# Four cross-attention layers on eight cores: a planner's order worked out anew, with the last tile's normalisation behind the last products

## The chip, the cores and the metric

The kernel runs on one Trainium2 chip, on 8 of its cores, with one batch element on each core and no exchange between them. The metric is the device time of the slowest core, in microseconds (us). A core has TensorE (PE, matmuls), VectorE (DVE), ScalarE (ACT), GpSimd (POOL) and SyncE (SP), which here issues nearly all DMAs. Each engine works through its own queue in order and waits on semaphores for the others.

## The reference

Four layers, each a cross-attention of 112 queries to 375 context tokens, with 20 heads of 16 channels (320 in all), an output projection, a bias and a residual. The layers differ in how the context tokens are divided and what is added; cut to what matters:

```python
# layer 0: four softmaxes over parts of the tokens (77 text, 4, 4, the rest), outputs added
out = sdpa(q, k_txt, v_txt) + sdpa(q, k_obj, v_obj) + sdpa(q, k_oth, v_oth) + sdpa(q, k_ip, v_ip)
# layer 1: 367 text tokens, and 8 more whose scores get a mask from boxes
out = sdpa(q, k, v) + sdpa(q, k_ip, v_ip, mask=ip_mask)
# layer 2: two softmaxes over 77 and 298 tokens, outputs added
out = attend(q, k, v) + attend(q, k_ip, v_ip)
# layer 3: 371 tokens, and 4 whose scores get a semantic term
p_t = softmax(q @ k_t.T * scale)                       # 20 heads x 112 x 371
qsem = l2norm(p_t @ text)                              # text: 371 x 512
p_ip = softmax(q @ k_ip.T * scale + 0.5 * qsem @ l2norm(ip).T) * spatial_mask
out = p_t @ v_t + p_ip @ v_ip
# each layer: x = out @ W_out + b_out + x
```

## The kernel before, in words

The program is written out step by step, and a planner in the file decides in which order each engine does its steps. A step is a triple (kind, layer, number) on one engine. `make_plan` lists all steps with an assumed duration and the steps that they follow; `Plan.order` (line 241 on) works out for each step the longest way to the end, adds a hand-tuned number from the table `AHEAD` (line 212) for its kind and number, and then fills the engines: of the steps that could begin within `SLACK` of the earliest, the one with the longest way goes next. The result, `ORDER`, is a list for each engine, and the engine's block walks through it. The planner's durations are used for the order alone; the semaphores take care of what has to wait.

The steps that the change and the prediction's steps touch (l is the layer, g one of the 5 groups of 4 heads, c one of the 3 chunks of 128 tokens, k = 3g + c):

- `kv`: pieces of the key (K), value (V, VT) and small projections on PE into two PSUM banks `pieces` (lines 909 to 965); `kc` copies a finished piece out on ACT, `kl` makes the low part of a key tile on DVE.
- `kp` (line 827, 829): on SP, transfers that rearrange the keys of layers 1 to 3 from `k_parts` to `k_packed`. They start when `kc` and `kl` of the key tile are done.
- `W`, `WO`, `WQ` on SP: transfers of weights. SP issues in order, so the weights of layer 2 follow the packed keys and the output weights of layer 1.
- `wh` on ACT copies a landed weight tile to reduced precision (`parts`, 128x1280), `wl` on POOL makes the rest of it in four subtractions (line 1772). `wh 2` and `wh 3` are layer 2's two value weights, `L2_v` and `L2_vip`.
- `qs`, `qc`, `qd`, `ks`, `kcp`: selection of query and (in layer 0) key rows by matmuls and their copies. `kcp` is on DVE for even and on ACT for odd pairs.
- `s` (line 1021): scores of one head on PE, by queries; `mx` (line 1493): their maxima on DVE; `M` (line 1039): the maxima of a group transposed on PE; `mc`, `md`: copied beside the packed queries on ACT.
- `b` (line 1069): scores of group g, chunk c, by tokens, on PE; `e` (line 1349): their exponential on ACT, the probabilities. A `b` waits for the `e` two tiles before it, whose bank it uses.
- `pv` (lines 1086, 1092): probabilities times values for an output tile: groups 0 and 1, groups 2 and 3, and group 4 are the three tiles. `oc`: its copies to SBUF on ACT (`o_both`, `o_raw`). `nm` (function `normalize`, lines 1508 to 1530): the division by the sums on DVE, for the first two tiles of layers 0 to 2 finished by `nq` on POOL.
- `SS`, `sc`, `s1`, `s2`, `s3`, `P`, `pc`: scores, softmax and transposition of the small sets of tokens; `y` (line 1115): the output projection; `r` (line 1627): bias and residual.
- layer 3 alone, for the norm of `p_t @ text`: `ph` copies a probability tile at half size on ACT, `p2` doubles the rest of it (line 699, POOL, for group 4 on DVE), `g` (lines 1151, 1154) multiplies the tile with the tokens' gram matrix on PE, `z` (line 1618) multiplies the result with the probabilities on DVE, `zs` (lines 706, 708) adds the three tiles of a group, `N` (line 1195) sums over columns on PE. `n1` (line 1586) needs the last `N`, and behind it come a square root, an exponential, `P` and the last projection `ys` (line 1137). `H`: the heads' transposes on PE ahead of `n1`. `ip2`: two short instructions on DVE.

The last tile's `nm 3 2` waits for `oc 3 2`, and the third projection `y 3 2` waits for it. In the order before, DVE does it directly ahead of the last three `z`.

## Time and profile before

| | |
|---|---|
| time of 3 runs | 202.79, 200.83, 199.97 us; median 200.83 |
| profiled execution | 200.46 us, span of the slowest core (core 3) 198.5 us |
| spans of the cores | 192.6 to 198.5 us |
| PE busy | 182.5 us (92%), 1637 matmuls |
| DVE busy | 115.2 us (58%), 324 instructions |
| ACT busy | 110.1 us (55%), 270 instructions |
| POOL busy | 73.3 us (37%), 119 instructions |
| chain that ended last | PE 56%, DMA 11%, POOL 8%, SP's queue 8%, DVE 8%, no known wait 5%, ACT 2% |

The span runs from the first to the last instruction of a core; the time of an execution is a little longer than the slowest core's span. The chain is followed back from the last instruction: at each step to what released it, or to the instruction ahead of it on its engine. More than half of it is matmuls, so PE leads for most of the time; at the start DMAs lead, between layers 0 and 1 SP's issues, and in the last 35 us POOL and DVE. Busy times of PE are modelled at their ends, so a matmul's start is the surer number, and the time between two starts shows what a group of matmuls takes up. The granted clock is given as a share of full speed (1.00 is 2.4 GHz, 0.50 is 1.2 GHz).

### The profile page before, as it was taken

How to read it: one execution, taken by the hardware profiler on the slowest of the kernel's cores; microseconds unless marked ns; L12 is line 12 of the kernel's file. 1: busy time of each engine (PE TensorE's matmuls, PEld its weight loads, DVE VectorE, ACT ScalarE, POOL GpSimd, SP SyncE). 2: the span in 40 equal slices, each digit the busy share in tenths (PEclk: the TensorE clock that was granted, in tenths of full speed). 3: DMA queues.
4: the chain of work that ended last, by engine and by line, in shares of the span. 5: the costliest groups of instructions: out<-in, count | busy, mean ns of one | idle time of the engine just before them, and what ended most of it. 6: DMA issues, size and time to landing. Idle time of an engine off the chain costs nothing.

```text
span 198.5 us, 4546 instructions; the slowest of 8 cores (192.6 to 198.5 us)
## 1 busy us (share of the span) xinstructions
PE 182.5 (92%) x1637; PEld 158.2 (80%) x1637; DVE 115.2 (58%) x324; ACT 110.1 (55%) x270; POOL 73.3 (37%) x119
## 2 busy tenths in 40 slices
PE   0699979997999999979999999999999999999993
PEld 0488758676989975768889999999899689788882
DVE  6201368768457226647662488664528975499851
ACT  2406537678751066578733598855148998671040
POOL 8993007018762001476101515033000589980000
PEclk9999999999699999988999999999999999999965
DMA  6999899359823936970292450670040000000001
GB/s 169 235 305 298 224 262 355 117 144 292 270 87 92 221 89 140 250 290 3 70 162 63 109 193 0 132 143 23 5 94 3 0 0 3 3 3 0 0 0 29
DMA packets 12337, 24.23 MB, mean 122 GB/s; under 512 B 2480, under 2 KB 4892, under 8 KB 12316
## 3 DMA queue, kind: packets, MB, share of 16 engines
q1 hardware_dynamic: 12156, 23.93, 43.2%
q0 software_dynamic: 160, 0.02, 1.0%
q8 instruction: 13, 0.21, 0.5%
q14 instruction: 8, 0.07, 0.1%
HBM read 19.41 MB, written 0.14 MB: 98 GB/s over the span
## 4 chain that ended last, share of the span: by engine, by line
PE 56%; DMA 11%; POOL 8%; SPq 8%; DVE 8%; issue 5%; ACT 2%; DVEq 0%; POOLq 0%
PE pieces L909 15%; PE scores L1021 7%; PE scores_t L1069 6%; PE o_acc L1092 5%; DMA boxes<-in_boxes 5%; DMA weights<-in_L_v 4%; POOL weights L699 3%; DMA constants<-in_constants 3%; SPq L827 2%; PE pieces L913 2%; PE misc L965 2%; PE pieces L924 2%; SPq L805 2%; SPq L829 2%; PE o_acc L1086 1%
## 5 line engine op out<-in xcount | busy, mean ns | idle before, releaser
L1493 DVE TENSOR_REDUCE neg_max<-scores 112x1 fp32r<-112x77 f32 (+2 forms) x120 | 44.2, 409 | 22.9 <-PE scores L1021 21.7
L1349 ACT ACTIVATE probs<-scores_t 128x448 f32<-128x448 f32 (+3 forms) x60 | 31.4, 537 | 6.0 <-PE scores_t L1069 5.8
L1021 PE MATMUL scores<-k_packed,q_packed 114*112 114x368 f32 (+2 forms) x80 | 29.6, 385 | 1.3 <-DVE k_packed L1487 1.1
L1772 POOL TENSOR_TENSOR parts<-weights,parts 128x320 fp32r<-128x320 f32 x24 | 20.2, 873 | 23.2 <-ACT parts L1254 23.2
L1069 PE MATMUL scores_t<-q_packed,k_packed 114*128 114x224 f32 (+3 forms) x120 | 23.7, 293 | 1.8 <-ACT probs L1349 1.7
L1069 PEld LDWEIGHTS scores_t<-q_packed,k_packed 114*128 114x128 f32 (+3 forms) x120 | 20.2, 192 | 3.9 <-ACT probs L1349 2.0
L909 PE MATMUL pieces<-parts,ctx_parts 128*128 128x320 f32 (+4 forms) x120 | 21.8, 316 | 0.0
L699 POOL TENSOR_TENSOR weights<-probs,parts 128x448 f32<-128x448 f32 (+1 forms) x12 | 13.5, 1151 | 19.4 <-ACT parts L1254 19.4
L913 PE MATMUL pieces<-ctx,weights 128*128 128x298 f32 (+1 forms) x40 | 14.0, 477 | 6.8 <-DMA weights<-in_L_kip 6.8
L1021 PEld LDWEIGHTS scores<-k_packed,q_packed 114*112 114x112 f32 x80 | 13.7, 175 | 6.7 <-issue 2.1
L909 PEld LDWEIGHTS pieces<-parts,ctx_parts 128*128 128x128 f32 (+4 forms) x120 | 17.8, 181 | 0.2 <-issue 0.2
L909 PE MATMUL pieces<-ctx_parts,parts 128*128 128x368 f32 (+1 forms) x72 | 16.4, 357 | 0.0
L1092 PE MATMUL o_acc<-probs,v 128*32 128x112 f32 (+3 forms) x480 | 15.5, 271 | 0.0
L1254 ACT ACTIVATE q_packed<-scores_t 50x224 fp32r<-50x224 f32 x40 | 13.7, 351 | 3.2 <-PE scores_t L980 2.1
L1151 PE MATMUL pieces<-parts,gram 128*128 128x448 f32 (+3 forms) x42 | 14.7, 378 | 0.4 <-issue 0.4
L1254 ACT ACTIVATE q_packed<-misc 2x224 fp32r<-2x224 f32 x40 | 13.8, 346 | 2.0 <-PE misc L1039 1.3
L913 PEld LDWEIGHTS pieces<-ctx,weights 128*128 128x128 f32 x40 | 7.9, 218 | 8.4 <-issue 6.8
L1092 PEld LDWEIGHTS o_acc<-probs,v 128*32 128x32 f32 (+3 forms) x480 | 12.5, 115 | 1.6 <-issue 1.6
L909 PEld LDWEIGHTS pieces<-ctx_parts,parts 128*128 128x128 f32 x72 | 12.6, 201 | 0.3 <-issue 0.3
L1643 DVE TENSOR_TENSOR q_parts<-misc,q_parts 128x336 fp32r<-128x336 f32 x4 | 2.0, 507 | 17.4 <-ACT q_parts L1254 17.4
L1618 DVE TENSOR_TENSOR weights<-pieces,weights 128x448 f32<-128x448 f32 (+1 forms) x14 | 8.5, 621 | 5.0 <-PE pieces L1151 3.3
L1719 POOL TENSOR_TENSOR small_k_heads<-small_k,constants 128x128 f32<-128x128 f32 (+3 forms) x6 | 1.7, 298 | 25.0 <-ACT small_v L1254 17.1
(194 smaller groups left out, 362.0 us busy)
## 6 DMA issues: line engine op xcount, KB each, us to landing
k_packed<-k_parts SPq DMA_DIRECT2D x18, 188.0 KB, 4.2
weights<-in_L_k SPq DMA_DIRECT2D x8, 320.0 KB, 6.8
weights<-in_L_v SPq DMA_DIRECT2D x8, 320.0 KB, 9.2
weights<-in_S_k SPq DMA_DIRECT2D x8, 320.0 KB, 9.7
weights<-in_S_v SPq DMA_DIRECT2D x8, 320.0 KB, 9.1
wq<-in_L_q SPq DMA_DIRECT2D x4, 480.0 KB, 5.7
ctx<-in_ctx SPq DMA_DIRECT2D x4, 375.0 KB, 11.3
weights<-in_L_kip SPq DMA_DIRECT2D x4, 320.0 KB, 4.4
```

The lines of the kernel that those rows point to most:

```text
L699: e.tensor_tensor(P2[g % 2][0:r, i, :], PT[(GROUPS * 3 + g) % 4][0:r, i, :], PTS[0:r, g % 2, i, :], ALU.subtract).then_inc(p_double[g in D ...
L909: last = mm(out, left, right, start=(k == 0 and n == 0), stop=(k == NCK - 1 and n == 2))
L913: last = mm(dst[:, t0:m], key_channels(w, k, i), ct[:, k, t0:m], start=(k == 0), stop=(k == NCK - 1))
L1021: mm(SB_[0:SQ, h % 2, 0:n], QP[0:XROWS, u, half, :], KP[l % 2][0:XROWS, u, 0:n], start=True, stop=True).then_inc(s_ready, 1)
L1069: last = mm(dst[:, t, :, :], KP[l % 2][0:XROWS, 2 * g + t, 128 * c:128 * c + r], QP[0:XROWS, 2 * g + t, :, :], start=True, stop=True)
L1092: last = mm(OT[32 * j:32 * j + 32, lo:lo + SQ], value_columns(VA[l % 2], c, GH * g + j)[0:r, :], PT[G % 4][0:r, c, j * SQ:(j + 1) * SQ], s ...
L1151: last = mm(dst[0:r, 0:GH * SQ], GM[0:rj, j, 128 * i:128 * i + r], PTS[0:rj, g % 2, j, :], start=start, stop=(stop and j > i))
L1254: return nc.scalar.activation(dst, src, ACT.Copy, scale=scale)
L1349: nc.scalar.activation(PT[G % 4][0:r, c, :], ST[0:r, n % 2, 0:GH * SQ], ACT.Exp, scale=SCALE).then_inc(exp_done, 1)
L1493: last = v.tensor_reduce(MX[:, h // GH, h % 2, h % GH // 2, s:s + 1], SB_[0:SQ, h % 2, t0:t1], AX.X, ALU.max, negate=True)
L1618: v.tensor_tensor(ZT[g % 2][0:r, i, :], gram_bank(k)[0:r, 0:GH * SQ], P2[g % 2][0:r, i, :], ALU.mult).then_inc(z_ready, 1)
L1772: last = g_.tensor_tensor(WS[:, l % 2, 1, k, :], W[:, SLOT[SPLIT[l]], k, :], WS[:, l % 2, 0, k, :], ALU.subtract)
```

## The change

Four things change, all in the planner's numbers: `SLACK` and the whole table `AHEAD` are new; a transfer of packed keys is planned at 2.2 us (first two key tiles) and 0.9 us (third) where it was 0.5; a column sum of the last group is planned at 0.8 us, as the others are, where it was 0.45; and the planner now lets the normalisation of layer 3's last tile follow the last three products `z`. (`normal` is the last `nm` that was added, in layer 3 at group 4 that of the last tile; a step's fourth entry is the list of steps that it follows.)

```diff
-SLACK = 0.132
+SLACK = 0.112
...
 AHEAD = {
-    ("M", 0): 327, ("M", 2): 2, ("M", 3): 12.5, ("N", 3): 20.5, ("P", 0): 330.5, ("SS", 1): -1, ("SS", 3): 27,
...
+    ("M", 1): 24, ("M", 2): 4.5, ("M", 3): 1.5, ("P", 0): 2, ("P", 1): -64.5, ("SS", 0): 1, ("SS", 1): -2,
...
                     add("SP", "kp", l, 3 * i + r, 1.3, [made[KPARTS[r]], past("kcp", l - 1, PAIRS - 1),
-                                                            past("b", l - 2, CHUNKS - 1)], 0.5, "kp")
+                                                            past("b", l - 2, CHUNKS - 1)], (2.2, 0.9)[i - 1], "kp")
...
-                add("DVE", "nm", l, n, us, [("oc", l, n), past("nq", l, n - 2), ("nq", l, n - 1) if TWO[l] and n == LAST else None])
+                normal = add("DVE", "nm", l, n, us, [("oc", l, n), past("nq", l, n - 2), ("nq", l, n - 1) if TWO[l] and n == LAST else None])
...
                         add("DVE", "z", l, k, us_dve(448), [("g", l, NT * g + 2), ("p2", l, k), ("N", l, g - 2)])
-                        add("PE", "N", l, g + i, 0.45, [("z", l, k), ("pv", l, LAST)])
+                        plan.steps[normal][3].append(("z", l, k))
+                        add("PE", "N", l, g + i, 0.8, [("z", l, k), ("pv", l, LAST)])
```

The steps are the same on every engine, and SP's order is the same too. PE, DVE, ACT and POOL get new orders throughout. Three places of them follow; line numbers after the change are 3 higher from the planner's `make_plan` on.

PE in layer 0, from the value products of head groups 0 and 1 on (`o_acc` are those products, `misc<-ident_r,neg_max` a step `M`, `scores_t` a step `b`, `misc<-small_k_heads,q_full` the step `SS`, `pieces<-small_rows` a value piece of the small tokens, `pieces<-ctx_parts` keys of layer 1). Before:

```order
L1092 MATMUL o_acc<-probs,v 32x112 x12
L1039 MATMUL misc<-ident_r,neg_max 66x112 x2
L1021 MATMUL scores<-k_packed,q_packed 112x368
L1069 MATMUL scores_t<-q_packed,k_packed 128x2x112 x2
L1069 MATMUL scores_t<-q_packed,k_packed 111x2x112 x2
L1039 MATMUL misc<-ident_r,neg_max 66x112 x2
L1069 MATMUL scores_t<-q_packed,k_packed 128x2x112 x4
L909 MATMUL pieces<-ctx_parts,parts 128x368 x6
```

And now:

```order
L1095 MATMUL o_acc<-probs,v 32x112 x12
L1072 MATMUL scores_t<-q_packed,k_packed 128x2x112 x2
L1054 MATMUL misc<-small_k_heads,q_full 112x64 x2
L1054 MATMUL misc<-small_k_heads,q_full 112x32
L1072 MATMUL scores_t<-q_packed,k_packed 111x2x112 x2
L1024 MATMUL scores<-k_packed,q_packed 112x368 x2
L945 MATMUL pieces<-small_rows,constants 80x160
L1042 MATMUL misc<-ident_r,neg_max 66x112 x2
L1024 MATMUL scores<-k_packed,q_packed 112x368
L1072 MATMUL scores_t<-q_packed,k_packed 128x2x112 x4
L1042 MATMUL misc<-ident_r,neg_max 66x112 x2
L1072 MATMUL scores_t<-q_packed,k_packed 111x2x112 x2
```

The small scores, two of the heads' scores and a value piece have moved behind the value products, and the third tile of group 3 (`b 0 11`) ahead of layer 1's keys.

ACT in layer 1, around the copy of the value weights (`parts<-weights`; `probs` is a step `e`, `q_packed<-misc` a copy of maxima). Before, from the second copy of group 1's maxima on:

```order
L1254 ACTIVATE q_packed<-misc 2x2x112
L1349 ACTIVATE probs<-scores_t 111x448
L1254 ACTIVATE parts<-weights 128x1280
L1349 ACTIVATE probs<-scores_t 128x448
L1254 ACTIVATE q_packed<-misc 2x2x112 x2
```

And now, from the copies of group 2's maxima on:

```order
L1257 ACTIVATE q_packed<-misc 2x2x112 x2
L1352 ACTIVATE probs<-scores_t 128x448
L1352 ACTIVATE probs<-scores_t 111x448
L1257 ACTIVATE small_v_heads<-pieces 80x160
L1352 ACTIVATE probs<-scores_t 128x448
L1257 ACTIVATE parts<-weights 128x1280 x2
L1352 ACTIVATE probs<-scores_t 128x448
```

The copy stood between the exponentials `e 1 2` and `e 1 3`; now it stands between `e 1 6` and `e 1 7`, and the copy of the second value weights, which came after `e 1 7`, directly behind it.

DVE at the end of layer 3 (`o_heads<-o_both` ends `nm 3 1`, `weights<-weights` is `zs 3 3`, `o_heads<-o_raw` ends `nm 3 2`, `weights<-pieces` and `weights<-misc` are the last three `z`, `sem_norm` begins `n1`). Before:

```order
L1528 TENSOR_TENSOR o_heads<-o_both,sums 128x112
L706 TENSOR_TENSOR weights<-weights 128x448
L708 TENSOR_TENSOR weights<-weights 115x448
L1513 STREAM_SHUFFLE sums<-o_raw 128x112
L1521 RECIPROCAL sums<-sums 128x112
L1528 TENSOR_TENSOR o_heads<-o_raw,sums 128x112
L1618 TENSOR_TENSOR weights<-pieces,weights 128x448 x2
L1618 TENSOR_TENSOR weights<-misc,weights 115x448
L1586 TENSOR_SCALAR sem_norm<-o_acc 112x20
```

And now:

```order
L1531 TENSOR_TENSOR o_heads<-o_both,sums 128x112
L1621 TENSOR_TENSOR weights<-pieces,weights 128x448 x2
L1621 TENSOR_TENSOR weights<-misc,weights 115x448
L1579 TENSOR_SCALAR ip_inv_norm<-ip_inv_norm 112x4
L1580 RECIPROCAL ip_inv_norm<-ip_inv_norm 112x4
L1516 STREAM_SHUFFLE sums<-o_raw 128x112
L1524 RECIPROCAL sums<-sums 128x112
L1531 TENSOR_TENSOR o_heads<-o_raw,sums 128x112
L1589 TENSOR_SCALAR sem_norm<-o_acc 112x20
```

The three instructions of `nm 3 2` have gone behind the three products, with `ip2` ahead of them, and `zs 3 3` has left this place for one ahead of the doubled probabilities of group 4. GpSimd, too, now does `zs 3 2` ahead of `p2 3 11`.

## Rows read from the trace of the kernel before

**Rows 1.** Busy time by stretch, core 3 (columns in the first line).

```profile
core 3: us, PE busy (x) PEld busy (x) DVE busy (x) ACT busy (x) POOL busy (x), PEclk, DMA share, GB/s
104.10:143.60 39.50, 39.50 (x409) 37.48 (x408) 23.35 (x72) 23.75 (x54) 10.07 (x16) 1.00 0.34 83
```

**Rows 2.** Timeline of PE, core 3, layer 0's scores (start, duration, [idle before <-releaser]).

```profile
27.37 0.42 PE L1021 MATMUL scores<-k_packed,q_packed 114*112 114x368 f32 x1 [1.07 <-DVE k_packed L1487]
27.63 0.86 PE L1001 MATMUL scores_t<-k_parts,k_packed 128*114 128x376 f32 x4
...
36.65 0.57 PE L1021 MATMUL scores<-k_packed,q_packed 114*112 114x368 f32 x1
37.35 0.68 PE L1069 MATMUL scores_t<-q_packed,k_packed 114*128 114x224 f32 x4
```

**Rows 3.** Timeline of PE, core 3, end of layer 0.

```profile
48.98 0.30 PE L1039 MATMUL misc<-ident_r,neg_max 112*66 112x112 f32 x2 [1.32 <-ACT q_packed L1254]
...
57.97 0.40 PE L1086 MATMUL o_acc<-probs,v_text 77*32 77x112 f32 x8
```

**Rows 4.** Timeline of PE, core 3, layer 1.

```profile
85.78 0.46 PE L1069 MATMUL scores_t<-q_packed,k_packed 114*111 114x224 f32 x2 [1.68 <-ACT probs L1349]
...
92.12 1.17 PE L913 MATMUL pieces<-ctx,weights 128*128 128x298 f32 x4
```

**Rows 5.** Timeline of ACT, core 3, end of layer 0.

```profile
46.83 0.45 ACT L1254 ACTIVATE o_both<-o_acc,quadrant_halves 128x224 f32<-128x224 f32 x1 [0.55 <-PE o_acc L1092]
...
47.73 0.35 ACT L1254 ACTIVATE q_packed<-misc 2x224 fp32r<-2x224 f32 x1
48.11 0.54 ACT L1349 ACTIVATE probs<-scores_t 128x448 f32<-128x448 f32 x1
```

**Rows 6.** Timeline of ACT, core 3, layer 1.

```profile
84.03 1.27 ACT L1254 ACTIVATE parts<-weights 128x1280 fp32r<-128x1280 f32 x1 [2.08 <-DMA weights<-in_L_v]
```

**Rows 7.** Busy time of PE and granted clock by stretch, core 3.

```profile
core 3: us, PE busy (x), PEclk, DMA share, GB/s
...
50.00:53.40 3.40, 3.40 (x15) 0.50 0.88 309
...
87.50:91.00 3.50, 3.50 (x50) 0.51 0.17 64
```

**Rows 8.** Timeline of PE, core 4, end of layer 0.

```profile
core 4 of [0, 1, 2, 3, 4, 5, 6, 7], span 192.7 us
...
46.83 0.30 PE L1039 MATMUL misc<-ident_r,neg_max 112*66 112x112 f32 x2 [1.32 <-ACT q_packed L1254]
...
54.63 0.40 PE L1086 MATMUL o_acc<-probs,v_text 77*32 77x112 f32 x8
```

**Rows 9.** Timeline of PE, core 4, layer 1.

```profile
82.30 0.47 PE L1069 MATMUL scores_t<-q_packed,k_packed 114*111 114x224 f32 x2 [1.53 <-ACT probs L1349]
...
87.04 0.42 PE L913 MATMUL pieces<-ctx,weights 128*128 128x298 f32 x1
```

**Rows 10.** SP's issues in layer 1, and the page's median to landing.

```profile
77.27 1.10 SPq L788 DMA_DIRECT2D weights<-in_L_vip  x2
...
weights<-in_L_vip SPq DMA_DIRECT2D x4, 320.0 KB, 9.2
```

**Rows 11.** Timeline of DVE, core 3, the last stage.

```profile
173.48 1.10 DVE L1511 TENSOR_TENSOR sums<-sums,sums_odd 128x112 f32<-128x112 f32 x1
...
182.19 0.28 DVE L1511 TENSOR_TENSOR sums<-sums,sums_odd 128x112 f32<-128x112 f32 x1
...
184.78 0.27 DVE L1513 STREAM_SHUFFLE sums<-o_raw 128x112 f32<-128x112 f32 x1
...
186.16 1.15 DVE L1618 TENSOR_TENSOR weights<-pieces,weights 128x448 f32<-128x448 f32 x2
...
189.46 0.18 DVE L1586 TENSOR_SCALAR sem_norm<-o_acc 112x20 f32<-112x20 f32 x1 [1.62 <-PE o_acc L1195]
```

**Rows 12.** Timeline of PE, core 3, the last stage.

```profile
172.66 0.92 PE L1195 MATMUL o_acc<-ones,weights 128*112 128x1 f32 x8 [0.40 <-ACT o_raw L1254]
...
181.63 0.44 PE L1151 MATMUL pieces<-parts,gram 128*128 128x448 f32 x1 [0.35 <-issue]
...
186.83 2.52 PE L1195 MATMUL o_acc<-ones,weights 128*112 128x1 f32 x24 [0.29 <-DVE weights L1618]
```

16 rows, old and new, of the table AHEAD are left out of this document.

## The prediction

> **What bounds the kernel now.** Four views, in this order. First the stretches of the time by engine: from 104.1 to 143.6 us, two of four layers, TensorE is busy without a gap [rows 1], so a new order of work has nothing to win there. Where TensorE is full, time is only gained where it waits. So the second view is TensorE's timeline, read for its idle times. On core 3, the slowest, three idle times of over 1 us stand between the first scores and the last stage: 1.07 us ahead of the first score [rows 2], 1.32 us in layer 0 ahead of the maxima of the last head group [rows 3], 1.68 us in layer 1 ahead of a probability tile [rows 4]. Third, ScalarE at these places: in layer 0 it waits for the value products of head groups 0 and 1, copies them out, and only then the exponential and the maxima that TensorE needs follow [rows 5]; in layer 1 it stands 2.08 us at `wh 2`, the copy of layer 2's value weights, whose transfer has not landed, with `e 1 3` queued behind it [rows 6].
>
> Fourth, the granted clock: after the wait in layer 0 and after that in layer 1 it is 0.50 and 0.51 on core 3 [rows 7], the lower of its two levels (1.2 instead of 2.4 GHz). Core 4 had idle times of 1.32 and 1.53 us at the same two places [rows 8, 9] and went on at full speed. That gives the price of a fall: from the maxima to the value products of the last tile core 3 takes 57.97 - 48.98 = 8.99 us and core 4 54.63 - 46.83 = 7.80, so 1.2 us [rows 3, 8]; from the probability tile to the next layer's keys 92.12 - 85.78 = 6.34 against 87.04 - 82.30 = 4.74, so 1.6 us [rows 4, 9]. Core 4's whole span is 192.7 us [rows 8], where core 3's is 198.5.
>
> **The change, part by part.** It alters numbers of the planner alone. Every engine runs the same steps as before, SyncE even in the same order, so no work is added or removed, and the transfers start as early as what releases them. The sum is made against the profiled execution (200.46 us; 198.5 of it is the span, 2.0 lies around it), which is 0.4 under the median of the runs, 200.83.
>
> *Start.* The first score and the even packed keys wait for VectorE's box mask [rows 2]. The second key selection moves ahead of that wait; two take 0.86 us [rows 2], one thus 0.4. Later a score is followed by a probability tile after 0.70 us, where 0.26 is what a score takes up [rows 2]; that wait is for the last packed keys on ScalarE, which now come ahead of the maxima's copies. That is another 0.4. Gain 0.8 (0 to 0.9).
>
> *Layer 0, last head groups.* The order of TensorE now puts `SS`, two scores, a value piece and a maxima step behind `pv 0 0`; ScalarE does `wh 0` ahead of the copies of `pv 0 0`. I walked both queues with the durations of these rows: an exponential is 0.54, a copy of maxima 0.35 [rows 5]. The copies now lie beside that work, but `b 0 9`, `b 0 10` and `b 0 11` then come up one after the other, each waiting for the exponential two tiles before it: about 0.65 + 0.3 + 0.5 us. So one wait of 1.32 becomes three that are together as long. I take a gain of 0 (from -0.5, if a copy more comes between, to 1.3, if all is hidden).
>
> *Clock in layer 0.* No wait of over a microsecond is left ahead of layer 1's keys, so I take the fall as gone: 1.2 (0 to 1.2).
>
> *Layer 1.* `wh 2` moves behind `e 1 6`, and `wh 3` (the image value weights) now directly behind `wh 2`. ScalarE would have been free for `wh 2` at 84.03 - 2.08 = 81.95 [rows 6]. Four exponentials (4 x 0.54), two copies of maxima (2 x 0.35) and a small one now come first, about 3.2 us: 85.1, when the weights (84.0) have landed. `wh 2` takes 1.27, so `wh 3` is ready at 86.4. Its transfer is issued in two halves from 77.27 on, the second about 0.5 later, and 9.2 us is the median to landing [rows 10]: 87.0. `wh 3` to 88.3, then `e 1 7` and two copies: 89.5. These wait for it on ScalarE: `e 1 7`, the maxima of group 3, `oc 1 0`, `e 1 8`; and TensorE's `M 1 4` and `b 1 9` wait for those. TensorE without its wait is at `b 1 5` at 85.78 - 1.68 = 84.1, and the work up to `M 1 4` is core 4's 4.74: 88.8. So 0.7 to 0.8 us of waiting is left of 1.68: gain 0.9 (0 to 1.7). All of this hangs on when layer 1's keys are done, since SyncE's transfers follow that; an earlier layer 0 shifts both sides alike.
>
> *Clock in layer 1.* With that wait halved I take the fall as gone: 1.6 (0 to 1.6). The Trainium skill speaks against this and the 1.2 above: TensorE: Matmul & The Clock Gate, section "A second HAM failure mode: psum-queue depth-cycling", tells of a kernel whose short pauses between groups of matmuls were enough to switch the clock. By it the two falls would stay although the waits are short, and the sum would lack 2.8 us; the rows here show the fall only behind waits of 1.3 us and more, and not on every core.
>
> *Layer 2.* Nothing to gain [rows 1]; a new order can only add. Value products of groups 2 and 3 now come ahead of the last three probability tiles; a walk of the queues finds no wait of TensorE, but some tenths more of switching. Cost 0.3 (0 to 1).
>
> *Tail.* VectorE is the busy engine there. Normalising the last tile (`nm 3 2`, 186.16 - 184.78 = 1.4 us [rows 11]) stands directly ahead of the last three products `z`; now it stands behind them, where VectorE waited 1.62 us for the column sums `N` [rows 11]. `zs 3 3` and the `z` before it come ahead of the doubled probabilities, `nm 3 0` behind `z 3 9`. What is late next is TensorE: ahead of the first `N` stand `g 3 14`, `N 3 3` and the heads' transposes, and of all idle time of TensorE in this stage only 0.40 + 0.35 + 0.29 = 1.0 us can go [rows 12]. The moved step is then itself on the path: about 1.4 us and two short instructions behind the last `z`, against the 1.62 that the column sums take, so a little of the gain is lost. I take 0.8 (0 to 1.0).
> One price in it is uncertain. An addition of `nm 3 0` took 1.10 us with GpSimd busy and 0.28 in `nm 3 1` with GpSimd idle [rows 11]; beside GpSimd's sums and last doubled tile I price it once again with that 0.82, as before. The Trainium skill (SBUF — State Buffer, "Who interferes with whom") says that a VectorE instruction with two SBUF inputs waits out a GpSimd instruction that reads SBUF. Three of `nm 3 0` have two, so by the rule up to 3 x 0.82 = 2.5 us, 1.6 more than in the sum.
>
> Sum: 0.8 + 0 + 1.2 + 0.9 + 1.6 - 0.3 + 0.8 = 5.0, and 200.46 - 5.0 = **195.5 us**.
>
> **Rivals.**
> *The clock still falls* at both places on the slowest core, since pauses remain (the skill's rule above): 195.5 + 1.2 + 1.6 = 198.3. For it: three waits in a row in layer 0, 0.8 us in layer 1, and eight cores of which one suffices. Against: core 4 kept its clock through two longer waits.
> *Layer 1's wait only changes its cause*: `wh 3` is now ahead of `e 1 7`, and if its weights land 0.9 us later than I put them, TensorE waits as long as before and falls: 195.5 + 0.9 + 1.6 = 198.0. For it: in that stretch `wh 2` already waited for its transfer; against: 9.2 us is a median of four.
> *The tail loses instead*: `nm 3 0` beside GpSimd costs 1.6 more, and the doubled probabilities, `nm 3 1` and the last `z` are queued behind it on VectorE: 195.5 + 1.6 = 197.1.
> *The change doesn't do what it says*: the waits come back elsewhere in the same size, as every AHEAD number is new: about 200.5.
> *Slower than before*: the clock, once down at the three waits of layer 0, stays down through the dense work that follows. Its place is the stretch of layer 1's keys and values, its price half its length; from 10 us on the 5.0 of the sum are gone, and 20 us give 205.5. Against it: both falls in dense work ended after 3.4 and 3.5 us [rows 7].
>
> **How the numbers follow.** A measurement of this kernel can tell about 2% from no change, so faster is under 196.8 and slower over 204.8. Chances: the forecast 0.46 (alone it spans 193.2 to 197.2, by the bounds of start, layer 1 and tail), the clock 0.20, the wait's new cause 0.13, the tail 0.06, nothing 0.05, slower 0.10. Under 196.8 lie 0.42 of the forecast and 0.08 of the near rivals: 0.50. Over 204.8 lies 0.08, the rest, 0.42, between. The range 192.8 to 200.6 leaves out the slower case and the edges of the others.
>
> **What would show it.** In the profile after: no granted clock of 0.5 between the first scores and the last stage on the slowest core, or the clock rival is right. ScalarE's idle time at the weight copies in layer 1 under 1 us, with the landing of the image value weights as what ends it. TensorE's idle times at `b 0 9` to `b 0 11` 0.3 to 0.7 each, and none of over 1 us in layers 1 and 2. In the tail VectorE goes from `nm 3 1` straight into three `z`, `nm 3 2` lies behind them, and the first of the last column sums follows the heads' transposes with no wait. It would be wrong if layers 2 and 3 up to the first gram product took longer than before: these I count at a loss of 0.3, and layer 2 alone is a fifth of the span.

## The result, and the profile of the changed kernel

| | before | changed |
|---|---|---|
| median of the runs taken side by side | 201.81 us (199.97 to 220.25, 4 runs) | 197.14 us (196.77 to 198.80, 4 runs) |
| ratio, with its 95% interval | 1 | 0.985 [0.980, 0.990] |
| profiled execution, span of its slowest core | 200.46, 198.5 us (core 3) | 196.77, 194.3 us (core 6) |
| spans of the cores | 192.6 to 198.5 us | 192.6 to 194.3 us |

The change gains 3.7 us from profiled execution to profiled execution (4.2 in the slowest span; 0.5 more lies around it), where 5.0 were forecast; 197.1 us is inside the range that was given, the gain smaller than its likeliest value. By the 2% that the prediction set as its measure this counts as no clear difference, though the ratio's interval lies clear of 1: the time is not under 196.8 us, to which 0.50 had been given. Ratios here set only executions near each kernel's fastest against each other, and the kernel before spreads over 3% with the mean clock of its slowest core (0.98 down to 0.95 in the last session), so its median of all runs (200.1 to 200.4 in the later sessions) gives larger differences than the ratios do; both are told.

The fastest core needs as long as before. What has gone is the spread: no core stands out any more. The page of the changed kernel shows one dip of the clock in its second fifth, and a chain that is mostly matmuls:

```profile
span 194.3 us, 4545 instructions; the slowest of 8 cores (192.6 to 194.3 us)
...
PEclk9999999999699999999999999999999999999968
...
PE 76%; SPq 11%; DMA 7%; DVE 2%; issue 1%; ACT 1%; DVEq 0%
```

At a few places of the two orders TensorE has done the same steps. The time from one such place to the next is taken from the starts in TensorE's timelines, on the slowest core of each (the 51st step is the one with number 50 from nought, early in the probability tiles of layer 0; `kv V11` is the second value tile of layer 1, first piece; `os 1 0` the first output products of layer 1's small tokens):

| stretch of TensorE | before, core 3 | changed, core 6 | gain | forecast |
|---|---|---|---|---|
| first matmul | 6.84 | 6.36 | 0.5 | - |
| to the 51st step | 29.19 | 27.66 | 1.5 | 0.8 |
| to `kv V11` (the rest of layer 0) | 29.90 | 31.56 | **-1.7** | 0 + 1.2 |
| to `os 1 0` (layer 1) | 33.77 | 30.76 | 3.0 | 0.9 + 1.6 |
| to `N 3 3` (layers 2 and 3) | 85.19 | 85.73 | -0.5 | -0.3 |
| to the end | 13.6 | 12.2 | 1.4 | 0.8 |

**Layer 0** is the line that went the other way. Granted clock by stretch, first core 6, then core 7, the only one whose clock held (columns as in [rows 1]):

```profile
47.10:49.10 2.00, 1.47 (x9) 0.94 (x7) 1.94 (x9) 1.81 (x5) 1.82 (x4) 1.00 0.96 305
49.10:52.60 3.50, 3.48 (x30) 2.99 (x32) 2.59 (x7) 3.16 (x7) 2.98 (x9) 0.51 0.98 320
...
47.80:51.20 3.40, 3.39 (x75) 2.92 (x75) 2.67 (x7) 3.13 (x8) 2.88 (x9) 1.00 0.99 277
```

From the same step on, core 6 gets through 30 matmuls in 3.5 us and core 7 through 75 in 3.4. Before, two cores fell here; now seven do. Six of the seven take 30.7 us for this stretch, core 7 takes 29.54. Core 6 takes 31.56 because a weight came late on it: from the start of the piece that needs it to the score behind it 1.56 us pass, on core 5 0.68.

```profile
36.69 0.73 PE L932 MATMUL pieces<-weights,ctx 128*32 128x320 f32 x4 [0.17 <-DMA weights<-in_S_v]
```

In this profile a fall here did not make a core late in the end. From `N 3 3` to the end the seven cores take 12.25 to 12.29 us and core 7 takes 13.80, so its span is 193.2 us, and cores 1 and 3, which fell, have 192.6. Why a core that keeps its clock here loses more of it in the last stage is not shown. What stands ahead of the fall, in TensorE's timeline on core 6 (it answers to [rows 3]):

```profile
45.21 0.69 PE L1054 MATMUL misc<-small_k_heads,q_full 128*112 128x64 f32 x6
...
46.88 0.33 PE L1042 MATMUL misc<-ident_r,neg_max 112*66 112x112 f32 x2
47.21 0.39 PE L1024 MATMUL scores<-k_packed,q_packed 114*112 114x368 f32 x1
48.06 1.00 PE L1072 MATMUL scores_t<-q_packed,k_packed 114*128 114x224 f32 x4 [0.45 <-ACT q_packed L1257]
48.90 0.28 PE L1042 MATMUL misc<-ident_r,neg_max 112*66 112x112 f32 x2
```

and on ScalarE (to [rows 5]), with VectorE's copies of the small scores among them:

```profile
45.43 0.54 ACT L1257 ACTIVATE o_raw<-o_acc 128x448 f32<-128x448 f32 x1
45.85 0.55 ACT L1352 ACTIVATE probs<-scores_t 128x448 f32<-128x448 f32 x1
45.94 0.45 DVE L1557 TENSOR_SCALAR small_scores<-misc 112x64 f32<-112x64 f32 x3 [2.23 <-PE misc L1054]
47.24 0.72 ACT L1257 ACTIVATE q_packed<-misc 2x224 fp32r<-2x224 f32 x2 [0.84 <-PE misc L1042]
```

The one named wait of TensorE is 0.45 us, a third of the old 1.32. It ends not with an exponential but with the copies of group 3's maxima. ScalarE stood 0.84 us for `M 0 3`, which TensorE reaches only behind `SS`, `b 0 8`, two scores and a value piece. It may also start only when VectorE has taken the small scores of `SS` out of the same bank, but that was done at 46.39 us and `M 0 3` started at 46.88, with no gap behind the value piece: its place in TensorE's order held it. Shorter losses stand around the named wait. As ends of matmuls are modelled, they show best from start to start, here on core 7, whose clock held: the score ahead of `b 0 9` takes 0.85 us, where a score takes 0.17 to 0.26, and `b 0 9` 0.52, where it took 0.28 on core 4 before.

**Layer 1** went better than forecast. ScalarE on core 6 (to [rows 6]), then TensorE's `M 1 4` and `b 1 9`:

```profile
84.39 1.26 ACT L1257 ACTIVATE parts<-weights 128x1280 fp32r<-128x1280 f32 x1
86.02 1.27 ACT L1257 ACTIVATE parts<-weights 128x1280 fp32r<-128x1280 f32 x1 [0.37 <-DMA weights<-in_L_vip]
87.20 0.53 ACT L1352 ACTIVATE probs<-scores_t 128x448 f32<-128x448 f32 x1
```

```profile
87.90 1.01 PE L921 MATMUL pieces<-ctx,weights 128*128 128x77 f32 x8
88.71 0.32 PE L1042 MATMUL misc<-ident_r,neg_max 112*66 112x112 f32 x2
88.86 0.43 PE L1072 MATMUL scores_t<-q_packed,k_packed 114*128 114x224 f32 x2
```

The image weights are waited for by ScalarE, 0.37 us, and TensorE does not wait at all: key pieces of layer 2 stand ahead of `M 1 4`. No clock falls between 53 and 181 us on any core.

**The tail** is as the order has it. VectorE (to [rows 11]) goes from `nm 3 1` into the three products and does `nm 3 2` behind them, and is done with it when the column sums are:

```profile
182.20 0.28 DVE L1531 TENSOR_TENSOR o_heads<-o_both,sums 128x112 f32<-128x112 f32 x1
182.39 1.15 DVE L1621 TENSOR_TENSOR weights<-pieces,weights 128x448 f32<-128x448 f32 x2
...
184.40 0.28 DVE L1516 STREAM_SHUFFLE sums<-o_raw 128x112 f32<-128x112 f32 x1
...
186.03 0.18 DVE L1589 TENSOR_SCALAR sem_norm<-o_acc 112x20 f32<-112x20 f32 x1 [0.16 <-PE o_acc L1198]
```

TensorE (to [rows 12]) comes to the last column sums without a wait, 1.38 us from the start of `N 3 3`, where it took 1.93:

```profile
182.06 0.85 PE L1198 MATMUL o_acc<-ones,weights 128*112 128x1 f32 x8
...
183.44 2.48 PE L1198 MATMUL o_acc<-ones,weights 128*112 128x1 f32 x24
```

### The profile page after: what moved, and what is told of

It is laid out like the page before. It is cut to its first block, busy times and chain, and to the rows that moved or that the text cites. A ratio compares the mean times of both kernels' runs of the same rounds, so it can differ in the third digit from the quotient of the medians.

```text
span 194.3 us, 4545 instructions; the slowest of 8 cores (192.6 to 194.3 us)
## 1 busy us (share of the span) xinstructions
PE 182.3 (94%) x1637; PEld 157.3 (81%) x1637; DVE 116.4 (60%) x324; ACT 110.0 (57%) x270; POOL 73.3 (38%) x119
## 4 chain that ended last, share of the span: by engine, by line
PE 76%; SPq 11%; DMA 7%; DVE 2%; issue 1%; ACT 1%; DVEq 0%
PE pieces L912 19%; PE scores_t L1072 7%; PE scores L1024 7%; DMA weights<-in_S_v 7%; PE o_acc L1095 6%; PE pieces L1154 5%; SPq L791 5%; PE pieces L916 3%; PE misc L968 3%; SPq L808 3%; PE pieces L1157 3%; PE pieces L932 3%; PE o_acc L1198 3%; PE scores L1118 2%; DVE neg_max L1496 2%; PE scores_t L1118 2%
## 5 line engine op out<-in xcount | busy, mean ns | idle before, releaser
L1072 PE MATMUL scores_t<-q_packed,k_packed 114*128 114x224 f32 (+3 forms) x120 | 24.4, 293 | 0.5 <-ACT q_packed L1257 0.5
L1072 PEld LDWEIGHTS scores_t<-q_packed,k_packed 114*128 114x128 f32 (+3 forms) x120 | 19.2, 188 | 3.8 <-issue 1.5
L702 POOL TENSOR_TENSOR weights<-probs,parts 128x448 f32<-128x448 f32 (+1 forms) x12 | 13.6, 1151 | 19.7 <-ACT parts L1257 19.6
L1095 PE MATMUL o_acc<-probs,v 128*32 128x112 f32 (+3 forms) x480 | 14.9, 263 | 0.0
L1095 PEld LDWEIGHTS o_acc<-probs,v 128*32 128x32 f32 (+3 forms) x480 | 12.0, 112 | 0.8 <-issue 0.3
```

Source lines behind the costliest of these rows:

```text
L702: e.tensor_tensor(P2[g % 2][0:r, i, :], PT[(GROUPS * 3 + g) % 4][0:r, i, :], PTS[0:r, g % 2, i, :], ALU.subtract).then_inc(p_double[g in D ...
L1072: last = mm(dst[:, t, :, :], KP[l % 2][0:XROWS, 2 * g + t, 128 * c:128 * c + r], QP[0:XROWS, 2 * g + t, :, :], start=True, stop=True)
L1095: last = mm(OT[32 * j:32 * j + 32, lo:lo + SQ], value_columns(VA[l % 2], c, GH * g + j)[0:r, :], PT[G % 4][0:r, c, j * SQ:(j + 1) * SQ], s ...
```

## The experiments

The theory after the result: the gain is made by two moves, that of the weights' copies in layer 1 and that of `nm 3 2`; the new order of layer 0's end takes part of it back, by its short pauses and by the clock that they bring down. The rivals are that the falls in layer 0 have nothing to do with its order, that layer 1's gain needs more than the moved copies, and that TensorE is late in the tail anyway.

In the edits, `move(engine, step, behind)` takes a step out of that engine's list in `ORDER` and puts it behind another. `planned(True)` runs the planner with the old numbers and `planned(False)` with the new ones; each gives the order and the planned starts.

| run | median, us (runs) | ratio to before | clock falls in layer 0, cores |
|---|---|---|---|
| e8_new_again | 197.27 (10) | 0.988 [0.983, 0.993] | 4 of 8 |
| e1_old_layer0_end | 195.71 (6) | 0.991 [0.987, 0.996] | 0 |
| e2_filled_pauses | 196.68 (10) | 0.996 [0.992, 0.999] | 0 |
| e9_maxima_sooner | 196.44 (10) | 0.997 [0.994, 1.000] | 0 |
| e3_weights_only | 195.32 (7) | 0.989 [0.985, 0.993] | 2 |
| e7_filled_layer1 | 197.72 (10) | 0.994 [0.990, 0.999] | 1 |
| e4_tail_back | 198.86 (10) | 1.006 [1.003, 1.009] | 5 |
| e6_tail_only | 198.38 (4) | 0.989 [0.976, 1.003] | 1 |
| e5_weights_and_tail | 195.08 (4) | 0.980 [0.973, 0.987] | 1 |
| e12_filled_tail | 197.15 (11) | 0.995 [0.989, 1.001] | 1 |
| e10_new_start | 195.35 (4) | 0.985 [0.956, 1.014] | 1 |
| e11_start_and_fill | 193.94 (4) | 0.979 [0.968, 0.991] | 0 |

e1 to e4 shared one session (before: 200.28), e5 to e8 a second (200.07), e9 to e12 a third (200.35); ratios compare best within a session. Each session had its own chip.

### Layer 0: is it the order, and is it the pauses?

```diff
-ORDER = make_plan()
+(OLD_ORDER, OLD_BEGUN), (NEW, NEW_BEGUN) = planned(True), planned(False)
+ORDER = {}
+for engine in NEW:
+    order = [k for k in NEW[engine] if NEW_BEGUN[k] < NEW_BEGUN[("s", 0, 9)]]
+    order += [k for k in OLD_ORDER[engine] if k not in order and OLD_BEGUN[k] < OLD_BEGUN[("pv", 0, 1)]]
+    ORDER[engine] = order + [k for k in NEW[engine] if k not in order]
```

> The new kernel with the order of before in one stretch: every engine takes the old order from the score s 0 9 up to the value products pv 0 1, the new one ahead of it and behind it. Theory A (the new order of this stretch costs: undisturbed cores spent 0.7 us more on it, and the clock fell in it on seven of eight cores where it fell on two before): the stretch is back at about 2.4 us over its dense work instead of 4.5, the granted clock falls on at most three cores near 48 to 52 us, and the kernel is 1 to 2 us faster than the new one, 195 to 196 us. Rival B (the fall has nothing to do with the order of this stretch, but comes at this time of the program by itself): it falls on most cores again and the time stays at 197.

Theory A. No core falls in layer 0. From the 51st step to `kv V11` it takes 29.00 us (median of the cores) where the new order takes 30.74 with the fall and 29.54 on core 7 without it. The time is 1.4 to 1.6 us under the new kernel's. So in this stretch the new order costs about 0.5 us by itself and 1.2 by the clock.

```diff
+FILL = {('M', 0, 3): 1, ('b', 0, 9): 3, ('b', 0, 10): 2, ('M', 0, 4): 1, ('b', 0, 11): 1}
...
             for kind, l, n in ORDER["PE"]:
+                for _ in range(FILL.get((kind, l, n), 0)):
+                    pe.wait_ge(kv_used, NTH["K", 1, 0] - 1)
+                    mm(piece_bank(NTH["K", 1, 0])[0:SQ, 0:64], ONES[:, :], ONES[:, 0:64], start=True, stop=True)
```

> The new kernel with eight small matmuls more (112x112 by 64 columns, into a bank that nobody reads then) in the pauses of TensorE in layer 0: one ahead of M 0 3, three ahead of b 0 9, two ahead of b 0 10, one each ahead of M 0 4 and b 0 11. Theory A (the pauses between these short groups bring the clock down): no granted clock of 0.5 near 48 to 52 us on any core, or on one at most, and 1.0 to 1.4 us less on the slowest core, 196 us; the pauses themselves stay, as the semaphores do. Rival B (the fall is no matter of these pauses): it falls on seven or eight cores as in the new kernel, and the time is 197 or a little above it. Rival C (the fillers take up more than the pauses): no fall, but the value products pv 0 1 start no sooner than 49.8 to 51.7 us.

The same order, with something to multiply in the pauses. TensorE's timeline on core 6, and its granted clock by stretch:

```profile
46.78 0.71 PE L1224 MATMUL pieces<-ones 128*112 128x64 f32 x6
47.58 0.45 PE L1073 MATMUL scores_t<-q_packed,k_packed 114*128 114x224 f32 x2
47.87 0.52 PE L1224 MATMUL pieces<-ones 128*112 128x64 f32 x4
```

```profile
47.40:50.80 3.40, 3.31 (x43) 3.01 (x46) 3.26 (x11) 3.30 (x9) 2.86 (x9) 1.00 0.99 272
```

The clock holds on all eight cores, so the pauses were what brought it down; the stretch takes 29.60, nearly as on core 7 without fillers. As all the pauses are filled here, which of them would have sufficed is not shown. In the time only 0.5 to 0.6 us of the forecast 1.0 to 1.4 arrive. The 1.1 us that a core wins here (29.60 for 30.74) is taken back by the last stage on most: from `N 3 3` to the end it takes 13.42 us (median of the cores) where the changed kernel took 12.27. The slowest cores are two of those whose clock stays low all through it (1 and 3, from 183 us on).

```diff
+move("PE", ("SS", 0, 0), ("pv", 0, 0))
+move("PE", ("M", 0, 3), ("b", 0, 8))
```

> The new kernel with two steps of TensorE moved in layer 0: the small scores SS directly behind the value products pv 0 0, and the maxima M 0 3 directly behind b 0 8, ahead of two scores and a value piece. Theory A (M 0 3 waits for the small scores and VectorE's copies of them, ScalarE stands 0.84 us for M 0 3, and b 0 9 waits for the copies of those maxima): ScalarE's idle time there goes under 0.4 us, TensorE's wait of 0.45 us ahead of b 0 9 goes, pv 0 0 to pv 0 1 shrinks from 7.4 us (undisturbed) to about 6.7, the clock falls on fewer than half of the cores, and the time is 196 us. Rival B (ScalarE is late there anyway, with its weight copy and the two output copies ahead): the wait only changes its place, 197.3 us.

ScalarE and then TensorE on core 1:

```profile
45.14 0.55 ACT L1362 ACTIVATE probs<-scores_t 128x448 f32<-128x448 f32 x1
45.77 0.72 ACT L1267 ACTIVATE q_packed<-misc 2x224 fp32r<-2x224 f32 x2
```

```profile
46.80 0.39 PE L1034 MATMUL scores<-k_packed,q_packed 114*112 114x368 f32 x1 [0.25 <-DVE neg_max L1506]
47.03 0.60 PE L1082 MATMUL scores_t<-q_packed,k_packed 114*128 114x224 f32 x4
```

ScalarE's 0.84 us are gone, `b 0 9` waits no longer, no core falls. Both steps moved together, so their shares are not told apart. Two waits of 0.25 us for VectorE's maxima have come in their place, so `pv 0 0` to `pv 0 1` is 7.12 us and not the 6.7 expected (7.39 on core 7 of the new kernel). The time is 0.7 to 0.8 us less: the two moves give back half of what the order had cost.

### Layer 1: one move, and how much of it is the clock?

```diff
+move("ACT", ("wh", 2, 0), ("e", 1, 6))
+move("ACT", ("wh", 3, 0), ("wh", 2, 0))
```

> The kernel before with one edit: ScalarE copies layer 2's value weights behind e 1 6 (wh 2) and directly behind that (wh 3), as in the new order; all else is old. Theory A (layer 1's gain is this move alone): the wait of 1.7 us ahead of b 1 5 is gone, what is left at M 1 4 and b 1 9 is under 0.9 us, the clock does not fall in layer 1, and the slowest core loses 2.5 to 3 us: 198 us. Rival B (the gain came from the other moves in layer 1, and this one only carries the wait to wh 3): the slowest core waits as long at b 1 7 to b 1 9 and the clock falls there on two or three cores: 200.5 us, no change.

Better than theory A. The old kernel with this edit alone has 195.32 us, and all its seven executions lie under 196.2; of the new kernel's 14 on two other occasions two do. The ratios to before do not tell the two apart (0.989 against 0.985 and 0.988). TensorE has no named wait between 80 and 92 us on any core, and from `kv V11` to `os 1 0` all eight cores take 30.53 to 30.55 us, where before they took 30.27 to 35.18.

```diff
+FILL = {('b', 1, 5): 9}
```

(with the filler loop of e2, into the bank of `K 2 1`)

> The kernel before with nine small matmuls more (112x112 by 64 columns, into a bank nobody reads then, about 1.4 us in all) ahead of b 1 5, where TensorE waits 0 to 1.85 us for the exponential behind the weights' copy. The wait stays, only the clock can change. Theory A (the wait brings the clock down, and the fall costs 1.6 us and more beside the wait): no granted clock of 0.5 near 84 to 91 us on any core; the slowest cores lose 1.6 us or more, and the time is 198 us. Rival B (the fall needs no pause of TensorE, or the copy and its wait alone make the loss): the clock falls on two or three cores as before, 200.3 us or more.

TensorE on core 0, the fillers in the wait, and the clock behind it:

```profile
80.67 1.89 PE L1221 MATMUL pieces<-ones 128*112 128x64 f32 x18
```

```profile
80.00:84.00 4.00, 4.00 (x36) 3.87 (x36) 1.32 (x4) 3.40 (x7) 2.10 (x3) 1.00 0.99 284
84.00:88.00 4.00, 4.00 (x69) 3.50 (x67) 3.66 (x12) 3.43 (x8) 2.77 (x6) 1.00 0.41 150
```

Theory A. No core falls in layer 1 (three did before, one in e6). The stretch takes 32.03 to 32.19 us on all cores. That is 3.0 us or a little more under the worst core before (35.18), which is the clock, and 1.5 over e3: on a core that waited the fillers stand in the wait, but a core that did not (core 2, 30.27 before) now pays for them. In the medians, before to e7 is 2.4 us and e7 to e3, from another session, again 2.4; by the ratios it is 0.6% and 0.5%. So about half of layer 1's loss in the time was the wait and half the clock behind it.

### The tail

```diff
+move("DVE", ("nm", 3, 2), ("nm", 3, 1))
```

> The new kernel with one edit: VectorE normalises layer 3's last tile (nm 3 2) ahead of the last three products z again; all else is new. Theory A (the move takes 1.4 us of VectorE's work off the way to the last column sums, of which TensorE's transposes and its fourth column sum cover a part): the last product ends about 1.4 us later and the kernel is 0.7 to 1.4 us slower than the new one, 198 us. Rival B (TensorE is late there anyway, or the third projection y 3 2 now comes sooner and pays it back): within 0.3 us of the new kernel.

Theory A, and more than it said. TensorE on core 5:

```profile
182.46 4.64 PE L1207 MATMUL o_acc<-ones,weights 128*112 128x1 f32 x24 [0.86 <-DVE weights L1630]
```

The wait of 0.86 us is back (`N 3 3` to `N 3 4` 2.42 us instead of 1.38), and behind it the same 24 matmuls take 4.64 us, where the changed kernel needed 2.48 on core 6, its clock up nearly to their end, and 3.6 on core 7, whose clock had fallen. The time rises by 1.6 to 1.7 us, about 1.0 of it the wait. The rest goes with the clock: behind the start of `N 3 3` it is at 0.50 for 11.0 us of the span (median of the cores), in the changed kernel for 4.9.

```diff
+move("DVE", ("nm", 3, 2), ("z", 3, 14))
```

> The kernel before with one step moved: nm 3 2 behind the last z on VectorE. Theory A (in the old kernel the slowest core is set by layer 1's falls of the clock, and the tail's gain comes on top of every core): N 3 3 to N 3 4 shrinks from 1.94 us to 1.4, and the time falls by 0.6 to 1.5 us, to about 199 us where before has 200.3. Rival B (what the tail wins is lost to the clock or at the projections): 200.3 us.

The old kernel with this move alone: `N 3 3` to `N 3 4` shrinks from 1.93 to 1.47 us on every core, as expected. The time is open, as the interval holds 1: layer 1's wait, which differs from execution to execution, still decides (30.64 to 35.62 us from `kv V11` to `os 1 0` on the eight cores).

> The kernel before with three steps moved and nothing else: wh 2 behind e 1 6 and wh 3 directly behind it on ScalarE (as in e3_weights_only, 195.3 us), and nm 3 2 behind the last z on VectorE. Theory A (the two moves are the whole gain of the change, and the rest of the new order costs): the wait between the column sums N 3 3 and N 3 4 (1.94 us from start to start) shrinks to 1.4, the clock falls behind the last column sum on more cores, and it is 0.6 to 2 us faster than e3_weights_only: 193.5 to 194.7 us. Rival B (the tail's gain needs the new order of the steps around nm 3 2): 195.3 us, no change.

The moves of e3 and e6 together. Rival B by the time, theory A by the cores: six of eight spans are at 190.2 to 191.5 us (e3: one), but the slowest is 192.8, against 193.4. On core 5 TensorE comes to the sums without a wait, and the clock goes to 0.50 at 182.3 us, in the middle of them:

```profile
180.34 0.30 PE L1221 MATMUL scores<-constants,o_raw 128*112 128x128 f32 x1
180.47 2.81 PE L1206 MATMUL o_acc<-ones,weights 128*112 128x1 f32 x24
183.15 1.17 PE L1126 MATMUL pieces<-o_heads,wo 128*128 128x112 f32 x4
```

```diff
+FILL = {("N", 3, 4): 3, ("N", 3, 5): 2, ("N", 3, 6): 2}
```

(on e5, into a bank of `scores_t` that is free then)

> e5_weights_and_tail with seven small matmuls more in the last stage (112x112 by 64 columns, into a bank that is free then): three ahead of the column sum N 3 4, two each ahead of N 3 5 and N 3 6, 1.1 us in all. Theory A (the column sums, one column each, leave TensorE so little to do that the clock falls though it never waits): the clock stays at 1.00 through the column sums on all cores; they take 2.3 us plus 0.9, so cores that kept their clock lose 1 us and those that fell win up to 1.2: about 195 us, with a smaller spread. Rival B (more matmuls of that size do not hold it): the falls stay, 196 us.

Rival B, and worse: core 6.

```profile
182.56 0.90 PE L1207 MATMUL o_acc<-ones,weights 128*112 128x1 f32 x8
183.31 0.74 PE L1232 MATMUL scores_t<-ones 128*112 128x64 f32 x4
183.85 1.60 PE L1207 MATMUL o_acc<-ones,weights 115*112 115x1 f32 x8
```

On every core the clock still fell between 180.8 and 184.1 us, on six of them within the sums. Each filler is paid in full, since no wait covers it: from `N 3 4` to `N 3 5` it takes 1.30 us where e5 took 0.72. The time is 2.1 us over e5's.

### The new kernel again, and a version that beats both

> The new kernel itself once more, beside its parts on one chip. Theory A: 197 us, with the clock down at 48 to 52 us on most cores, 1.5 to 2 us over e3_weights_only and the kernel with the old order in layer 0's end. Rival B (the first comparison was one chip's chance): below 196 us or above 199.

As in the first comparison; the falls in layer 0 are on four cores in this execution, so they are frequent, not certain.

```diff
+    head = [k for k in NEW[engine] if BEGUN[k] < BEGUN["s", 0, 9]]
+    ORDER[engine] = head + [k for k in OLD_ORDER[engine] if k not in head]
...
+move("ACT", ("wh", 2, 0), ("e", 1, 6))
+move("ACT", ("wh", 3, 0), ("wh", 2, 0))
+move("DVE", ("nm", 3, 2), ("z", 3, 14))
```

> The new order up to the score s 0 9, from there the old order with the three moved steps of e5_weights_and_tail (wh 2, wh 3, nm 3 2). Theory A (the start's gain is real and stays): about 0.8 us less than e5_weights_and_tail on most cores up to pv 0 0, 194.3 us, the fastest of all. Rival B (the start is set by the arrival of the first weights, and the two orders only shift the waits): 195 us, no change.

Inconclusive: 195.35 us with an interval that holds 1, against 195.08 of e5. To the 51st step it takes 27.83 us (median) against 28.07.

```diff
+FILL = {("M", 0, 4): 7}
```

(on e10, with e2's loop)

> e10_new_start with seven small matmuls (112x112 by 64 columns) ahead of M 0 4, in the wait of 1.3 us of layer 0. Theory A (that wait brings the clock down on one or two cores of eight in some executions): no core falls at 47 to 52 us, and the time is that of e10_new_start or up to 0.5 us less. Rival B (the slowest core is set by the clock in the last stage): no change at all.

Theory A, at more than its bound: 193.94 us (193.46 to 194.24), no core falls in layer 0, the fastest of all, and 3.3 us under the new kernel, none of whose executions was under 195.67. Where the time beyond theory A's 0.5 us comes from is not shown. Without the fillers one core of eight fell in e10, so none in eight here is weak evidence for them.

## Why the prediction missed, step by step

**The step that failed** is "Clock in layer 0": "No wait of over a microsecond is left ahead of layer 1's keys, so I take the fall as gone: 1.2". The first half held, the second did not follow from it. I had read from [rows 3, 8] that only waits of 1.3 us and more bring the clock down, because no shorter one stood before a fall in that trace. With the new order it fell on 16 of 24 cores (three profiles) behind one wait of 0.45 us and shorter ones around it; with the old order and its one wait of 1.3 us on 9 of 64 (eight profiles); with the new order's pauses filled (e2) or shortened (e9) on none of 16. So the length of the longest wait was the wrong sign; the row of short pauses together was enough. On the compared cores layer 0 lost 1.7 us where 1.2 were to be won. These 2.9 us are more than the 1.3 us by which the forecast gain was missed; 0.8 of them is the order, 1.2 the clock, and the rest the late weight on core 6. The rule that I had set against my term, from the Trainium skill (TensorE: Matmul & The Clock Gate, "A second HAM failure mode: psum-queue depth-cycling": short pauses between groups of matmuls switch the clock), was the better guide in layer 0; in layer 1 no wait was left to try it on. By it the 1.2 stays lost there, and 195.5 + 1.2 = 196.7 is close to the time that was profiled, 196.77. That agreement is luck: the misses of the other terms cancel in it, and e2 gave back only 0.5 to 0.6 us when the fall went.

**Layer 0, last head groups**, mis-sized: 0 was taken with a bound of -0.5, measured -0.8 (core 7's 29.54 against 28.71 on core 4 before). I let the wait at `b 0 9` end with the exponential two tiles before it; it ended with `M 0 3` and the copies of its maxima, and `M 0 3` stood behind `SS`, `b 0 8`, two scores and a value piece in TensorE's order. With `SS` and `M 0 3` further ahead (e9) the stretch took 29.20.

**Layer 1**: the mechanism was right, the size too small. 0.7 to 0.8 us of waiting were to stay at `M 1 4` and `b 1 9`; none stayed, as the order puts key pieces ahead of them, and on six of eight cores the image weights had landed when ScalarE came to them. With the clock it is 3.0 us on this pair of cores against 2.5; the medians of all cores, most of which had no fall before, give 0.9 (31.72 to 30.81).

**Start**: 1.5 us on this pair, but medians of all cores give 0.5 (27.88 to 27.39), and e10 against e5 0.2. The rest differs from core to core in either kernel (27.05 to 29.19 before); what makes it differ is not shown. 0.8 was rather high.

**Layers 2 and 3**: 0.5 lost on this pair, 0.3 in the medians (85.20 to 85.54), 0.3 forecast.

**Tail**: right in its order of events, too small. The wait that could go was bounded by 1.0 us from [rows 12]; e4 shows 1.0 us of wait and 0.6 to 0.7 more, which goes with the clock behind it. The clock I had left out here while pricing it in layers 0 and 1. The rival that `nm 3 0` would lose up to 2.5 us beside GpSimd did not come. VectorE in the changed kernel, and GpSimd's last two instructions:

```profile
173.38 0.62 DVE L1513 SCALAR_TENSOR_TENSOR o_both<-o_raw,quadrant_halves,o_both 128x112 f32<-128x112 f32 x1
174.03 1.12 DVE L1514 TENSOR_TENSOR sums<-sums,sums_odd 128x112 f32<-128x112 f32 x1
...
176.08 0.27 DVE L1531 TENSOR_TENSOR o_heads<-o_both,sums 128x112 f32<-128x112 f32 x1
...
178.65 1.69 DVE L702 TENSOR_TENSOR weights<-probs,parts 128x448 f32<-128x448 f32 x3
```

```profile
172.72 1.15 POOL L711 TENSOR_TENSOR weights<-weights 115x448 f32<-115x448 f32 x1
173.82 1.20 POOL L702 TENSOR_TENSOR weights<-probs,parts 115x448 f32<-115x448 f32 x1
```

The addition takes 1.12 (1.10 in [rows 11]), the two-input step before it 0.62, where `nm 3 1` with GpSimd idle has 0.27 and 0.33: 0.85 + 0.29 = 1.1 us in all, as before. The third of the three, at 176.08 us, takes 0.27, as GpSimd is done at 175.02. The Trainium skill (SBUF — State Buffer, "Who interferes with whom") says that a VectorE instruction with two SBUF inputs contends with a GpSimd instruction that reads SBUF. The trace agrees: the two that ran beside GpSimd each ended 0.13 us behind the end of a GpSimd instruction that had begun before them. The 2.5 us did not come because one of the three met no GpSimd instruction and another met the end of one. And the doubled probabilities, which GpSimd no longer works beside, take 1.69 us for three where they took 3.29.

**Rivals**: "the clock still falls" came true at one of its two places, with the price it had named there. The slower case (the clock stays down through the dense stretch) did not: every fall in layer 0 ended after 3.4 to 3.5 us.

One sum in the chances was wrong too: the bounds of start (0 to 0.9), layer 1 (0 to 1.7) and tail (0 to 1.0) put the forecast alone between 194.4 and 198.0, not between 193.2 and 197.2, so those bounds do not carry the 0.42 of its 0.46 that was laid under 196.8.

## What to carry to other kernels

When a reorder replaces one long wait by several short ones, don't count the clock as safe: add up the pauses, and look at all cores to the end of the kernel, since the slowest of eight sets the time, and a core that keeps its clock in one stage may lose it in a later one. Where a pause can't be moved, a few small matmuls into a free bank can hold the clock: in layer 0 they cost next to nothing (29.60 us against 29.54), in layer 1 a core that had no wait paid 1.8 us (30.27 to 32.03). And of a large reorder, try its single moves on the old order: here one moved pair of copies gave a lower median than the whole new plan (195.32 against 197.1 to 197.3 us).

## What the runs showed of the hardware that was not expected

- The clock fell in the last stage at 182.3 us with no named wait of TensorE since 175.7 us (e5, core 5), while it ran column sums of one column each; 64-column fillers between them did not hold it (e12). Whether the column sums are the cause is not shown.
- A core that had fallen in layer 0 mostly fell later in the last stage: in the changed kernel the seven cores that fell near 48 to 49 us fell again at 184.4 to 185.7, the one that did not at 181.8. In e8 the four that fell did so again at 183.4 to 186.0, the other four fell at 181.5 to 183.5. Why one core of the same kernel loses it at 181.8 us and another at 188.8 (e1) stays open.
- An execution's time is that of the slowest of eight cores. Before, cores that did the same work took 30.27 to 35.18 us in layer 1, by the wait for a copy whose weights landed late (0 to 1.85 us) and by whether the clock then fell; with the copies moved it is 30.53 to 30.55.
